# Transformer decoder layer: normalisation and turns moved into the projection, weights loaded one stage earlier, lag of three in cross-attention, zero products in routing

**Profiler page.** How to read it: one execution, slowest core, us unless ns; L and a number is a source line. 1 busy time by engine, 2 the same in 40 slices (tenths; PEclk the granted TensorE clock), 3 DMA queues, 4 the chain that set the end, 5 groups by cost and what they waited for, 6 DMA issues and landing times. The chain is left out here.

```text
span 1104.3 us, 15807 instructions
## 1 busy us (share of the span) xinstructions
PE 1013.3 (92%) x5766; PEld 844.7 (76%) x5767; DVE 612.5 (55%) x1037; ACT 388.5 (35%) x736; POOL 333.4 (30%) x255
## 2 busy tenths in 40 slices
PE   9799989996799978999999998759999999999997
PEld 8798878885468857878787786647888888887886
DVE  3758777885543334373645547672276445557271
ACT  3366756673232122120211212421245425344241
POOL 0258675842010000000000000245164453556262
PEclk9899999997799987999999999769999999999999
DMA  9413333423842131001111001755165653566300
GB/s 334 143 44 92 102 96 97 112 80 96 288 176 79 38 132 48 31 9 48 39 49 39 1 1 48 255 185 178 32 222 179 235 178 116 207 225 213 113 23 25
DMA packets 76260, 127.23 MB, mean 115 GB/s; under 512 B 12487, under 2 KB 25511, under 8 KB 75184
## 3 DMA queue, kind: packets, MB, share of 16 engines
q1 hardware_dynamic: 70288, 111.84, 30.6%
q0 software_dynamic: 4880, 12.59, 3.5%
q10 hardware_dynamic: 1040, 2.10, 0.5%
HBM read 112.03 MB, written 17.89 MB: 118 GB/s over the span
## 5 line engine op out<-in xcount | busy, mean ns | idle before, releaser
L65 PE MATMUL f_up<-f_w_hi,f_xT_lo 128*128 128x512 f32 x320 | 129.5, 405 | 1.4 <-DVE f_xT_lo L60 1.4
L67 PE MATMUL f_up<-f_w_hi,f_xT_hi 128*128 128x512 f32 x320 | 125.8, 393 | 0.0
L66 PE MATMUL f_up<-f_w_lo,f_xT_hi 128*128 128x512 f32 x320 | 125.5, 392 | 0.0
L1306 DVE TENSOR_TENSOR f_w_lo<-f_raw,f_w_hi 128x1024 fp32r<-128x1024 f32 (+1 forms) x58 | 104.2, 1827 | 3.1 <-issue 2.0
L1306 POOL TENSOR_TENSOR f_w_lo<-f_raw,f_w_hi 128x2048 fp32r<-128x2048 f32 x18 | 96.1, 5361 | 30.2 <-ACT f_w_hi L1402 30.1
L1402 ACT CAST f_w_hi<-f_raw 128x2048 fp32r<-128x2048 f32 x48 | 91.8, 1915 | 36.8 <-PE f_up L67 18.3
L1002 POOL COPY s_v<-s_v_all 128x1024 f32<-128x1024 f32 x4 | 4.2, 1046 | 321.7 <-PE s_ring L67 321.7
L611 ACT ACTIVATE x_attn<-x_score,x_negmax 128x257 f32<-128x257 f32 x128 | 59.1, 475 | 53.7 <-DVE x_negmax L639 53.7
L67 PEld LDWEIGHTS f_up<-f_w_hi,f_xT_hi 128*128 128x128 f32 x320 | 60.6, 189 | 13.4
L65 PEld LDWEIGHTS f_up<-f_w_hi,f_xT_lo 128*128 128x128 f32 x320 | 60.7, 190 | 13.2 <-DVE f_xT_lo L60 1.8
L66 PEld LDWEIGHTS f_up<-f_w_lo,f_xT_hi 128*128 128x128 f32 x320 | 60.8, 190 | 11.7
(11 more groups left out here) (299 smaller groups left out, 2541.2 us busy)
## 6 DMA issues: line engine op xcount, KB each, us to landing
f_raw<-in_w SPq DMA_DIRECT2D x32, 1024.0 KB, 5.1
f_raw<-in_ffn_wo SPq DMA_DIRECT2D x16, 1024.0 KB, 7.5
x_end_all<-last_key_weights SPq DMA_DIRECT2D x32, 256.0 KB, 3.5
o_raw<-ctx_out SPq DMA_DIRECT2D x8, 1024.0 KB, 4.8
ctx_out<-ctx_tile SPq DMA_DIRECT2D x22, 256.0 KB, 3.8
p_wq<-in_Wq SPq DMA_DIRECT2D x4, 1024.0 KB, 10.3
x_raw<-in_ctx SPq DMA_DIRECT2D x32, 128.0 KB, 2.8
o_wo<-in_Wo SPq DMA_DIRECT2D x4, 1024.0 KB, 10.0
```

The lines of the kernel that those rows point to most:

```text
L65: nc.tensor.matmul(out, lhs_lo, rhs_hi, start=first, stop=False)
L66: nc.tensor.matmul(out, lhs_hi, rhs_lo, start=False, stop=False)
L67: return nc.tensor.matmul(out, lhs_hi, rhs_hi, start=False, stop=last)
L1306: return engine.tensor_tensor(w_lo[:, p, at], raw[:, p, at], w_hi[:, p, at].bitcast(F32), ALU.subtract)
```

**Starting point.**

| | before |
|---|---|
| median of 3 runs | 1105.05 us |
| profiled execution's own time | 1106.08 us |
| span of its trace | 1104.3 us |
| PE (TensorE) busy | 1013.3 us, 92% |
| DVE (VectorE) busy | 612.5 us, 55% |
| ACT (ScalarE) busy | 388.5 us, 35% |
| POOL (GpSimd) busy | 333.4 us, 30% |

**Task.**

```python
# x (32, 32, 512); ctx (32, 257, 128); 16 heads; T = 32*32 = 1024 tokens; fp32
def xattn(q, kv):                         # latent cross-attention
    q_r = einsum over Wq, w_kc_q, W_qr of q           # 64 numbers a head
    kv  = kv * cos + rotate_half(kv) * sin
    k_r = einsum('bld,hdr->bhlr', kv, W_kr)
    a   = softmax(einsum('bhsr,bhlr->bhsl', q_r, k_r))
    c   = einsum('bhsl,bld->bhsd', a, kv)
    return einsum('bhsd,hkd->bshk', c, w_kc_kv).reshape(b, s, 2048) @ Wo.T
def attn(x): ...                          # 16 query heads, 4 key heads, causal mask, wq wk wv wo
def ffn(x): ...                           # top 2 of 8 experts, silu(x@w0)*(x@w1) @ wo
x = x + xattn(layernorm(x), ctx)
x = x + attn(layernorm(x))
x = x + ffn(layernorm(x))
```

**Change tried.** In cross-attention the lag goes from two steps to three, with three buffers of the shared last key and four of probabilities, and three buffers of outputs in place of six; during its last eight steps Wo and w_kc_kv are loaded. The projection's loop is written out; VectorE and ScalarE normalise each finished tile, and TensorE turns tiles 0 to 6, and wv, between the products of the next tile. Self-attention starts with the values (`v`) and turns tile 7 alone. In routing TensorE multiplies zeros in three places (4, 16 and 18 products), and VectorE and GpSimd swap pieces of the low half of the weights. Buffers of several stages get fixed, shared addresses.

```diff
@@ cross_attention
-        LAG = 2
-        THREE = 3
-        BUFS = 2
+        LAG = 3
+        ATTNS = 4
+        BUFS = 3
...
-                if b == 1:
+                if b == 2:
                     steps += keys(i, 1)
-                if more and b == 5:
+                if more and b == 6:
                     steps += keys(i + 1, 0)
...
+                wo_d = A["Wo"].rearrange("(c o) n -> o c n", o=P)
+
+                def load_wo(b):
+
+                    if b == 0:
+                        sp.wait_ge(ready, job["qr", SG - 1, PAIRS - 1] + 1)
+                        sp.dma_start(sh.kckv[:, :, :], A["w_kc_kv"].rearrange("h k c -> k h c")).then_inc(sh.kckv_in, 16)
+                    w = H * P // WO_GROUPS
+                    for piece in (2 * b, 2 * b + 1):
+                        g, c = divmod(piece, DCH)
+                        at = slice(g * w, (g + 1) * w)
+                        sp.dma_start(sh.wo[:, c, at], wo_d[:, c, at]).then_inc(sh.wo_in[g], 16)
...
                     share_end(n)
+                    if i == SG - 1:
+                        load_wo(b)
@@ project_context
+        TURN_AT, WV_AT = 11, 5
...
+        for t in range(NT):
+            steps += [("out", t, 0)]
+            if 1 <= t <= DCH:
+                steps += [("wvT", t - 1)]
+            steps += [("out", t, 1)]
+            if t > 0:
+                steps += [("xT", t - 1)]
+            steps += [("out", t, 2)]
+        heads = (0, WV_AT, TURN_AT, H)
...
-        with nc.Block(no_gpsimd_drain=True) as block:
+        with nc.Block() as block:
...
-                for g in range(H // HG):
-                    at = slice(g * HG * P, (g + 1) * HG * P)
-                    sp.dma_start(wo[:, :, at], wo_d[:, :, at]).then_inc(wo_in[g], 16)
-                    if g == 0:
-                        sp.dma_start(kckv[:, :, :], A["w_kc_kv"].rearrange("h k c -> k h c")).then_inc(kckv_in, 16)
...
+                    if t == 1:
+                        sp.wait_ge(ready, job["wm", H - 1] + 1)
+                        sp.dma_start(sh.wv[:, :, :], A["wv"].rearrange("(c k) d -> k c d", k=P)).then_inc(wv_in, 16)
...
+                def norm(t):
+                    ln.power(dve, t, t + 1)
+                    if t >= 4:
+                        dve.wait_ge(ready, job["xT", t - 4] + 1)
+                    ln.apply(t, xn[:, t % 4], sh.x[:, t]).then_inc(xn_done, 1)
...
+                        _, t, part = s
+                        if part == 0:
+                            if t == 0:
+                                dve.wait_ge(x_in, 16)
+                                dve.wait_ge(c_lo_done, 1)
+                            else:
+                                norm(t - 1)
+                            if t + 1 < NT:
+                                c_split(t + 1)
+                        elif part == 2:
+                            add(t)
+                            if t < NT - 1:
+                                ln.variance(dve, t, t + 1)
...
+                    elif s[0] == "xT":
+                        pe.wait_ge(xn_done, s[1] + 1)
+                        for c in range(DCH):
+                            mm = nc.tensor.transpose(bank[:, c * P:(c + 1) * P], xn[:, s[1] % 4, c * P:(c + 1) * P], sh.ident[:, :])
@@ self_attention
-        steps = [("xT", 0), ("xT", 1)] + [("wvT", c) for c in range(DCH)] + [("xT", t) for t in range(2, NT)]
-        steps += qk_weights(0) + [("v", t) for t in range(NT)]
+        steps = [("v", t) for t in range(4)] + qk_weights(0) + [("v", 4), ("xT", NT - 1)] + [("v", t) for t in range(5, NT)]
...
-                ln.variance(dve, 0, NT)
-                ln.power(dve, 0, NT)
+                ln.variance(dve, NT - 1, NT)
+                ln.power(dve, NT - 1, NT)
+                ln.apply(NT - 1, xn[:, :], sh.x[:, NT - 1]).then_inc(xn_done, 1)
@@ moe
+                nc.gpsimd.memset(idle_w[:, :].bitcast(F32), 0.0).then_inc(idle_set, 1)
+                nc.gpsimd.memset(idle_x[:, :].bitcast(F32), 0.0).then_inc(idle_set, 1)
...
-                pool.wait_ge(table_done, 1)
-                lo(0, 1)
                 pool.wait_ge(xT_ready, 1)
                 gather_rows(1, slice(1, 2))
-                for p in BY_POOL:
+                for p in (2, *BY_POOL):
                     lo(0, p)
...
+                dve.wait_ge(hi_done[1], 1)
+                write_lo(v, 1, 0, 1)
                 xT(0)
-                for p in (2, 3):
-                    dve.wait_ge(hi_done[p], 1)
-                    write_lo(v, p, 0, 2).then_inc(lo_done[p], 1)
+                write_lo(v, 1, 1, 2).then_inc(lo_done[1], 1)
+                dve.wait_ge(hi_done[3], 1)
+                write_lo(v, 3, 0, 2).then_inc(lo_done[3], 1)
...
+                def keep_busy(bank, count):
+
+                    for _ in range(count):
+                        nc.tensor.matmul(bank[:, :], idle_w[:, :], idle_x[:, :], start=True, stop=True)
+
+                pe.wait_ge(idle_set, 2)
+                keep_busy(up[1], 4)
                 pe.wait_ge(const_in, 48)
...
                 rank(1)
+                keep_busy(up[2], 16)
                 to_rows(0)
...
                 to_rows(1).then_inc(ids_ready, 1)
+                keep_busy(up[2], 18)
                 xT(0)
@@ decoder_layer
-        sh.ctx_stored = [ctx.enter_context(nc.semaphore(f"ctx_stored{u}")) for u in range(6)]
+        sh.ctx_stored = [ctx.enter_context(nc.semaphore(f"ctx_stored{u}")) for u in range(3)]
```

More of the change, by code:

```diff
@@ L49 @@
 MASKED = -3.0e38
+WO_GROUPS = 4
 AHEAD = 6
@@ L437, in cross_attention @@
         end = sb("end", [P, BUFS, 4])
-        end_all = sb("end_all", [P, BUFS, 4 * P])
-        attn = sb("attn", [P, THREE, 4, L])
+        attn = sb("attn", [P, ATTNS, 4, L])
         aT_hi, aT_lo = sb("aT_hi", [P, LC, BANK], F32R), sb("aT_lo", [P, LC, BANK], F32R)
-        negmax, total, recip = (sb(n, [P, THREE, 4]) for n in ("negmax", "total", "recip"))
-        more_out = sb("more_out", [P, OUTS - BT, H * S])
+        negmax, total, recip = (sb(n, [P, ATTNS, 4]) for n in ("negmax", "total", "recip"))
         tile_out = sh.ctx_tile[:, :, :].rearrange("p h t -> p (h t)").rearrange("p (b x) -> p b x", b=BT)
-        out = [tile_out[:, u] for u in range(BT)] + [more_out[:, u] for u in range(OUTS - BT)]
+        out = [tile_out[:, u] for u in range(OUTS)]
+        more_end = sb("more_end", [P, BUFS - 1, 4 * P])
+        end_all = [more_end[:, u] for u in range(BUFS - 1)] + [tile_out[:, OUTS]]
         out_done = sh.ctx_stored
@@ L451, in cross_attention @@
         raw_free, rot_done = sh.raw_free, sh.rot_done
-        end_done, end_out, end_in = sem("end_done"), [sem("end_out0"), sem("end_out1")], [sem("end_in0"), sem("end_in1")]
+        end_done, end_out, end_in = sem("end_done"), [sem(f"end_out{u}") for u in range(BUFS)], [sem(f"end_in{u}") for u in range(BUFS)]
         nat_hi, ends_done, kv_done = sem("nat_hi"), sem("ends_done"), sem("kv_done")
@@ L528, in share_end @@
                     row = sh.end_dram[n].rearrange("p g -> (p g)").unsqueeze(0).to_broadcast([P, 4 * P])
-                    sp.dma_start(end_all[:, u], row).then_inc(end_in[u], 16)
+                    sp.dma_start(end_all[u], row).then_inc(end_in[u], 16)
+                wo_d = A["Wo"].rearrange("(c o) n -> o c n", o=P)
[8 more added lines that the diff above has]
+                        sp.dma_start(sh.wo[:, c, at], wo_d[:, c, at]).then_inc(sh.wo_in[g], 16)
                 for n in range(B):
@@ L754, in project_context @@
         acc = [ctx.enter_context(nc.psum_tensor(f"o_acc{n}", [P, BANK], F32)) for n in range(2)]
-        wo_in, kckv_in, x_in = [sem(f"wo_in{g}") for g in range(H // HG)], sem("kckv_in"), sem("x_in")
+        x_in, wv_in, xn_done = sem("x_in"), sem("wv_in"), sem("xn_done")
         raw_in = [sem("raw_in0"), sem("raw_in1")]
@@ L763, in project_context @@
             steps += ([("woT", h + 2)] if h + 2 < H else []) + [("wm", h)]
-        job = {s: n for n, s in enumerate(steps)}
-        split = numbered(steps, ("wm",))
+        for t in range(NT):
[7 more added lines that the diff above has]
+        heads = (0, WV_AT, TURN_AT, H)
+        job = numbered(steps, ("woT", "wm", "wvT", "xT"))
+        split = numbered(steps, ("wm", "wvT", "xT"))
         C_SPLIT = ("wm", H - 6)
-        with nc.Block(no_gpsimd_drain=True) as block:
+        with nc.Block() as block:
             @block.sync
             def _(sp):
-                wo_d = A["Wo"].rearrange("(c o) n -> o c n", o=P)
-                for g in range(H // HG):
-                    at = slice(g * HG * P, (g + 1) * HG * P)
-                    sp.dma_start(wo[:, :, at], wo_d[:, :, at]).then_inc(wo_in[g], 16)
-                    if g == 0:
-                        sp.dma_start(kckv[:, :, :], A["w_kc_kv"].rearrange("h k c -> k h c")).then_inc(kckv_in, 16)
                 for u, stored in enumerate(sh.ctx_stored):
                     sp.wait_ge(stored, 16 * len(range(u, B, len(sh.ctx_stored))))
[L779 to L782, removed]
```

(151 more changed lines are left out.)

52 lines of the change are left out of this document (18 added, 34 removed).

**Effect.** Change in run time: -1.4%.

| | before | after |
|---|---|---|
| median | 1105.82 us (4 runs, 1104.22 to 1109.23) | 1093.13 us (4 runs, 1090.77 to 1095.79) |
| ratio to before | | 0.9861, interval 0.9837 to 0.9885 |
| profiled execution's own time / span | 1106.08 / 1104.3 us | 1090.77 / 1089.0 us |

What follows compares the result with a forecast made beforehand. TensorE was taken to set the time nearly everywhere (busy 92% of the span). Terms of -9.5, -14.5, -6.5 and -2 us took 1105 us down by 32.5 to about 1073 us, range 1062 to 1087.

Steps and rivals of the forecast that it cites:

- cross-attention: Cross-attention: a third step of lag hides TensorE's 10.8 us of probability-split waits, half given back, queue shared with Wo: -2 us.
- The slower side: Cross-attention: lag, fewer buffers and queued weights lengthen all 32 steps by 1 us, normalisation stalls projection; near 1110 us, chance 0.02.
- Into the projection: Border from cross-attention: the 8.9 us wait for Wo shrinks to about 2, clock returns sooner (2.5 us): -9.5 us.
- Into self-attention: Border after the projection: 22 us of normalisation and turns shrink to about 2, added turns cost 6.6: net -14.5 us.
- Routing: Routing: zeros fill TensorE's waits, so turns and first up product run faster and a row gather loses its wait: -6.5 us.

**Why the prediction was wrong.**

**The main cause.** The changed kernel loads 5 MB of projection weights during the last eight steps of cross-attention, on the queue of the engine (SyncE) that also carries a round trip of every step: a 2 KB write of the last key's weights to DRAM, a wait until it has landed, a read back. With the loads in between, a turn of that loop takes 7.9 us instead of 5.5, and the last part of cross-attention, from the row maxima of step 24 to the last product, takes 64.5 us instead of 47.6. With the loads alone put back into the projection it took 46.9 us and the kernel 1084.95 us in place of 1093.13; with the loads kept and the round trip left out for those eight batches it took 43.1 us and the kernel 1066.77 us.

**The step that failed: cross-attention, forecast at -2 us, measured +12.2 us** (-4.7 in the first 24 steps, +16.9 after them). The prediction read TensorE's 10.8 us of waits on the low halves of the probabilities as standing behind the last key, which holds for most of them: 6.9 us lie in the last four waits, each behind a wait of VectorE for the last key's weights (1.7 to 2.8 us). It also noted that Wo's transfers share the queue. Its terms leave 3.4 us for that (10.8 us hidden, half of it given back, 2 us of gain kept); the loads cost 17.6 us in this stage (64.5 us against 46.9 with the loads put back). The round trip it treated as a delay, which one more step of lag hides. It is a rate: the write is issued, waited for and followed by the read before the next turn can begin, 5.5 us a turn against 4.1 us for a step in which VectorE waits for nothing, so the loop already set the pace of the last steps before the change. The third step of lag gave slack once and paid it back in the tail: without the loads, but with the lag, the last part took 46.9 us against 47.6 before. In the first 24 steps, where most steps take 5.3 us or more in any case, the lag did help: 147.5 to 147.6 us in all four traces that have it, against 152.2. The slower side that the prediction named, a microsecond more in each of the 32 steps, had the right cause in it (the weights in the same queue) but not the place: the 24 steps without loads grew shorter, and the turns with loads grew by 2.4 us each.

**Where the stretch comes from.** With the loads put back a turn takes 5.7 us, so the loads add 2.2 us to each. About 1.0 us of that is SyncE's time to issue them, and 1.2 us is a longer wait between the issue of the small write and the read behind it (6.1 us against 4.9). With the loads issued by ScalarE the kernel took 1081.67 us and a turn 6.8 us: the issue time was gone, and the wait was 5.5 us, so 0.7 us of the 1.2 stayed with the loads in another queue. The Trainium skill's page "DMA: Bandwidth & Descriptors", section "Issuing engines are not separate DMA queues", says that transfers started by different engines run on the same 16 DMA engines, and that a second issuer saves only the issue time. The 0.7 us that stayed agree with the first. On the second these few turns differ, and the measurement decides: the wait for the small write fell too, from 6.1 to 5.5 us (its landing from 6.2 to 5.1, medians of six writes, two of which ran after the last load of the ScalarE run). ScalarE's own queue is not free either: its first two pieces held it for 3.16 us.

**Into the projection: forecast -9.5 us, measured -6.6 us.** The mechanism was right and one size was off. TensorE waited no more for Wo, but 6.2 us for the block to end, where 2 us were forecast: VectorE's last multiply-add waited 5.7 us for the last read of the round trip. From there to the first tile product it took 25.0 us instead of 28.9, more than the 2.5 us that were forecast for the clock. (The clock before was at 0.62 from 264 to 268 us and at 0.50 from there to 290, a little later than the prediction read it; in the changed kernel it was at 0.50 from 286 to 294 and at 1.00 from 296 on.) Without the round trip the border shrank to the 2.0 us that the prediction had put there, and the stretch from last product to first tile product to 25.7 us (266.6 to 292.23), 12.1 us less than before.

**Into self-attention: forecast -14.5 us, measured -13.5 us.** The mechanism was right and two of its sizes were somewhat off. Its terms (22 us of normalisation and turns shrinking to 2, 0.6 for tile 7, 2 for the clock, 6.6 for the added turns) add up to -14.8, not -14.5. The turns added inside the projection cost 5.3 us (6.6 forecast), nothing in the normalisation chain made TensorE wait there, and 18.8 us went behind it, where the terms give 21.4: self-attention's first product starts 1.8 us after the projection's last, at the full clock, where before the granted clock was 0.50 from 412 to 424 us.

**Routing: forecast -6.5 us, measured -6.6 us.** The mechanism was right: TensorE multiplied zeros while it waited, so its clock was up when the work came. The 16 zeros took 6.54 us and held the turns back by about 0.8 us (VectorE's part was ready at 715.23, the turns began at 716.07); the 24 turns took 2.84 us instead of 5.49, the clock was 1.00 from 716 us on, and from the turn of the first row tile to that of the second it took 10.6 us instead of 15.0, 1.8 of them a wait for the second row gather that is gone. How the prediction shared its 6.5 us between the gather and the rest it does not say; its terms with numbers (2.5 for the turns, 2.5 for the first up product, 1 lost to the zeros) make 4.0.

Together: +12.2 - 6.6 - 13.5 - 6.6 - 0.6 - 0.1 (other stretches) = -15.2 us, against -32.5. The cross-attention term is 14.2 us of the 17.3 missing, and the border, which hangs on the same round trip, another 2.9. The lag of three and the fewer buffers did not lengthen the last part: with both kept and the loads taken out it took 46.9 us, and with the lag alone back at two it kept its length (63.5 us) and the kernel was slower, 1100.71 us. The first 24 steps took 159.4 us there, more than the 152.2 of before at the same lag; VectorE waited 6.5 us in them for the last key's weights, against 4.2 before and none with the lag of three. Why they grew is open: fewer output buffers and moved key steps were not tried apart.

**What to carry to other kernels.**

A write, a wait for its landing and a read back on one in-order queue are a rate, not a delay: compare the time of one turn with the time of one step, and expect a deeper lag to help only if the turn is the shorter. Before bulk loads are moved earlier into "idle" DMA time, look for the smallest transfer in that time that something waits for; here the loads cost the small write's loop their issue time as long as they shared its queue (about 1.0 us a turn), and made the write land later from either queue (0.7 us a turn longer from the other one). Read the border behind such a stretch from the last transfer that any engine awaits there, not from the load that was moved.

**What the runs showed of the hardware.**

A 2 KB write to DRAM landed in 4.6 us (median, last steps before the change) beside 512 KB a step of other traffic, in 6.2 us with another 512 KB a step issued by the same engine, and in 5.1 us with these issued by another. The first two pieces of Wo behind the 1 MB of w_kc_kv held SyncE for 3.13 us at their issue, later pairs for 0.91 us. The same two pieces held SyncE for 3.14 and 2.93 us in two other runs, and ScalarE for 3.16 us when it issued them, so a burst can hold the issuing engine itself.

In the last part of cross-attention TensorE waited long enough to lose its clock as well: behind a wait of 4.05 us the granted clock was 0.50 (1.2 of 2.4 GHz) from 252 to 258 us, and 0.63 from 262 to 284, where before it was 1.00 until 264. VectorE's multiply-adds waited for the DMA in those steps.

The four zeros at the start of the routing did not hold the clock: the granted clock was 0.86 from 692 to 696 us and 0.50 from 696 to 700, and they took 2.07 us. With the 16 later ones it came back: 0.50 until 712, 0.58 from 712 to 716, then 1.00, where before it was 0.54 from 720 to 730.

The length of the stage before cross-attention differed by up to 4.8 us between traces that share its code (row maxima of step 0 at 73.49 to 78.26 us), which is why the stretches here are measured from landmark to landmark.
